# Attention scores with each head in its own 64-row half of TensorE

**Trace summary.** The page is one execution under the profiler, slowest core; times in us unless marked ns, Lnnn a source line. Parts: engine busy times, 40 slices in busy tenths (PEclk is TensorE's granted clock), DMA queues, the critical chain, the costliest instruction groups (busy, mean ns, idle before and its releaser), DMA issues. The chain is left out here.

```text
span 794.7 us, 12422 instructions
## 1 busy us (share of the span) xinstructions
PE 617.1 (78%) x4106; PEld 494.5 (62%) x4106; DVE 420.7 (53%) x1016; ACT 293.4 (37%) x691; POOL 271.1 (34%) x253
## 2 busy tenths in 40 slices
PE   4799689999406379799879979998579978999840
PEld 3598579888305256467556736655459866998730
DVE  6734934544284566555744627451673394444426
ACT  3426125545201025334442525246233512555520
POOL 3447257777309200100000000000244635777730
PEclk9879879999858589999989988999677898999985
DMA  7324013343436904451615260500132301333346
GB/s 239 91 72 137 1 47 107 113 160 106 140 133 210 152 12 160 81 81 40 178 21 80 80 160 14 68 2 1 36 109 63 100 1 47 107 101 101 107 144 232
DMA packets 50597, 76.18 MB, mean 96 GB/s; under 512 B 6528, under 2 KB 28896, under 8 KB 50528
## 3 DMA queue, kind: packets, MB, share of 16 engines
q1 hardware_dynamic: 42352, 54.74, 26.5%
q0 software_dynamic: 7808, 20.61, 8.4%
q10 hardware_dynamic: 384, 0.13, 0.1%
HBM read 46.23 MB, written 29.10 MB: 95 GB/s over the span
## 5 line engine op out<-in xcount | busy, mean ns | idle before, releaser
L1491 DVE TENSOR_REDUCE peak<-psum 128x1 f32<-128x128 f32 (+3 forms) x256 | 112.4, 484 | 86.3 <-PE psum L1309 81.7
L1306 PE MATMUL psum<-kx,qx 127*128 127x256 f32 (+2 forms) x256 | 89.9, 411 | 17.5 <-DMA qx<-extended_qk 16.4
L1228 ACT ACTIVATE probs<-psum 128x896 f32<-128x896 f32 x64 | 58.7, 918 | 52.5 <-PE psum L1333 52.4
L1330 PE MATMUL psum<-qx,kx 128*128 128x512 f32 (+1 forms) x128 | 45.1, 436 | 22.3 <-DMA qx<-neg_peak 18.8
L430 POOL TENSOR_TENSOR b_wglo<-raw,b_wghi 128x704 fp32r<-128x704 f32 x1 | 1.7, 1681 | 173.1 <-ACT b_wghi L493 173.1
L1306 PEld LDWEIGHTS psum<-kx,qx 127*128 127x128 f32 x256 | 47.3, 206 | 20.2 <-issue 16.6
L1191 POOL TENSOR_TENSOR x<-x,bo 128x1024 f32<-128x1024 f32 (+1 forms) x4 | 9.4, 2341 | 131.8 <-DVE xt L162 131.8
L1309 PE MATMUL psum<-mask_b,ident_b 128*128 128x128 bf16 x256 | 49.8, 237 | 0.0
L450 POOL DMA_INDIRECT mixed<-a_xt,a_put x39 | 38.9, 998 | 13.9 <-issue 8.5
L450 POOL DMA_INDIRECT mixed<-b_xt,b_put x39 | 38.5, 988 | 13.9 <-issue 9.8
L444 POOL DMA_INDIRECT a_xt<-normal,a_take x39 | 37.9, 972 | 14.1 <-issue 10.3
(11 more groups left out here) (328 smaller groups left out, 1916.7 us busy)
## 6 DMA issues: line engine op xcount, KB each, us to landing
extended_qk<-qkhi SPq DMA_DIRECT2D x32, 256.0 KB, 2.3
kx<-extended_qk SPq DMA_DIRECT2D x16, 384.0 KB, 9.0
qx<-extended_qk SPq DMA_DIRECT2D x16, 384.0 KB, 10.5
extended_qk<-qklo SPq DMA_DIRECT2D x16, 256.0 KB, 2.0
raw<-in_wg SPq DMA_DIRECT2D x16, 176.0 KB, 2.4
raw<-in_wu SPq DMA_DIRECT2D x16, 176.0 KB, 2.6
raw<-in_wd SPq DMA_DIRECT2D x16, 176.0 KB
x<-in_x SPq DMA_DIRECT2D x4, 512.0 KB, 6.4
```

What stands on the lines that cost most here:

```text
L1228: nc.scalar.activation(pr[:, off[0]:off[2]], psum[:, BANK_EARLY[s % 2]:BANK_EARLY[s % 2] + 2, :] .rearrange("p a c -> p (a c)")[:, 0:off[2 ...
L1306: pe.matmul(psum[:, bank, col:col + keys], qx[u][0:PEAK_ROW, t * UH + j, i * P:(i + 1) * P], kx[u][0:PEAK_ROW, j, 0:keys], start=col == 0, ...
L1330: pe.matmul(psum[:, bank + i, 0:S - i * P], keys(i), queries(i), start=True, stop=False, skip_group_check=True)
L1491: last = nc.vector.reduce_max(peak[:, at:at + 1], psum[:, ring[m % len(ring)], col:col + (i + 1) * P], AX_X)
```

**Timings so far.**

| what | before |
|---|---|
| time, median of 3 | 799.88 us |
| the profiled execution | 796.52 us, span 794.7 us |
| mean granted TensorE clock | 0.885 |
| attention's stretch in the span | about 239 to 565 us |
| TensorE matmul busy | 617.1 us (78%), 4106 matmuls |
| VectorE busy | 420.7 us (53%) |
| ScalarE busy | 293.4 us (37%) |
| max pass on TensorE, L1306 | 256 matmuls, 89.9 us |
| exp pass on TensorE, L1330 and L1343 | 128 matmuls each, 45.1 and 31.5 us |
| masks of the max pass, L1309 | 256 matmuls, 49.8 us |
| maxima on VectorE, L1491 | 256 reductions, 112.4 us |

**Task.**

```python
qkv = x @ Wqkv.T + b_qkv
q, k, v = jnp.split(qkv, 3, axis=-1)
...
scores = jnp.einsum('bqhd,bkhd->bhqk', q, k) * scale
bias = alibi_bias(H, S, x.dtype)
scores = scores + bias[None, :, None, :]
causal = jnp.tril(jnp.ones((S, S), dtype=bool))
scores = jnp.where(causal[None, None, :, :], scores, jnp.asarray(-1000000000.0, dtype=x.dtype))
p = jax.nn.softmax(scores, axis=-1)
ctx = jnp.einsum('bhqk,bkhd->bqhd', p, v).reshape(B, S, D)
return ctx @ Wout.T + b_out
```

**Patch.** Both heads of a pair now also share `qx`, each in its own 64 rows, so that the zeros are gone, and each half has its own row of ones (`kx`) and of peaks (`qx`). The matmuls of a head's scores read 63 rows (max pass) or 64 rows (exp pass) of its half. `both_early` and `both_late` issue a max pass of head k and an exp pass of head k + 1, which lies in the other half, by turns, and then the masks of both, which stay 128-row products. The order of the pieces is reversed (`PIECES`): tile 3 first, tiles 0 and 1 last. The peaks are placed by two DMAs instead of one.

```diff
...
 HPT = P // HD
 UH = HPT // 2
 ALIBI_ROW = 3 * HD
-PEAK_ROW = P - 1
+PEAK_ROW = P // 2 - 1
 
 
 def rows_of(f):
...
 
 
         kx = [sb(f"kx{u}", [P, UH, S], F32R) for u in range(2)]
-        qx = [sb(f"qx{u}", [P, 2 * UH, S], F32R) for u in range(2)]
+        qx = [sb(f"qx{u}", [P, UH, S], F32R) for u in range(2)]
         vx = sb("vx", [P, TT, H, 2 * HD], F32)
         peak = sb("peak", [P, P], F32)
         neg_peak = sb("neg_peak", [2 * UH * TT, P], F32R)
...
             return psum[:, BANK_M + n % 2 if is_first(b) else BANK_CTX, :]
 
 
-        PIECES = (((0, 0), (1, 256)), ((2, 0),), ((3, 0),))
+        PIECES = (((3, 0),), ((2, 0),), ((0, 0), (1, 256)))
         SMALL = (2 + TT) * 16
         ALL = range(len(PIECES))
         UP = 2 * UH * len(PIECES)
         PARTS = ((0, 1, 0), (0, 0, 1))
         EXTEND = 2 * 2 * 16
         STORED = 3 * 4 * 16
-        PLACED = 16
+        PLACED = 2 * 16
+        half_of = lambda t: slice((P // 2) * t, (P // 2) * (t + 1))
         U2 = 2 * UH
 
         def head(u, k):
...
                     feats = slice(UH * HD * u, UH * HD * (u + 1))
                     for t in range(2):
                         rows = slice((P // 2) * t, (P // 2) * t + ALIBI_ROW)
-                        for dst, n in ((kx[u][rows], 2 + t), (qx[u][rows, t * UH:(t + 1) * UH], t)):
+                        for dst, n in ((kx[u][rows], 2 + t), (qx[u][rows], t)):
                             sp.dma_start(dst.bitcast(F32), extended_qk[n, feats].rearrange("(h d) g c -> (d g) h c", d=HD))\
                                 .then_inc(extended[u], 16)
 
                 store(0)
                 sp.wait_ge(split_stored, STORED)
                 for u in range(2):
-                    sp.wait_ge(aug_loaded[u], 5 * 16)
+                    sp.wait_ge(aug_loaded[u], 6 * 16)
                     extend(u)
 
                 def body(b, ahead):
...
                     pool.memset(qx[u][:, :, :].bitcast(F32), 0.0).then_inc(zeroed, 1)
                     pool.wait_ge(zeroed, 2 * u + 2)
                     own = slice(u * UH, (u + 1) * UH)
-                    pool.dma_start(kx[u][PEAK_ROW:, :, :], aug_in[0][2:3, own, :]).then_inc(aug_loaded[u], 16)
                     for t in range(2):
+                        peak_row = slice((P // 2) * t + PEAK_ROW, (P // 2) * t + PEAK_ROW + 1)
+                        pool.dma_start(kx[u][peak_row, :, :], aug_in[0][2:3, own, :]).then_inc(aug_loaded[u], 16)
                         rows = slice((P // 2) * t + ALIBI_ROW, (P // 2) * t + ALIBI_ROW + 2)
                         pool.dma_start(kx[u][rows, :, :], aug_in[t][0:2, own, :]).then_inc(aug_loaded[u], 16)
-                        pool.dma_start(qx[u][rows, t * UH:(t + 1) * UH, :], aug_in[t][2:4, own, :]).then_inc(aug_loaded[u], 16)
+                        pool.dma_start(qx[u][rows, :, :], aug_in[t][2:4, own, :]).then_inc(aug_loaded[u], 16)
                 pool.wait_ge(small_loaded, SMALL)
 
                 def add_bias(b):
...
 
                 def place(u, n):
                     act.wait_ge(neg_done, n)
-                    act.dma_start(qx[u][PEAK_ROW:, :, :].bitcast(F32).rearrange("p h (i c) -> p (h i) c", c=P),
-                                 neg_peak[:, :].bitcast(F32)).then_inc(peak_placed, 16)
+                    for t in range(2):
+                        peak_row = slice((P // 2) * t + PEAK_ROW, (P // 2) * t + PEAK_ROW + 1)
+                        act.dma_start(qx[u][peak_row, :, :].bitcast(F32).rearrange("p h (i c) -> p (h i) c", c=P),
+                                      neg_peak[t * UH * TT:(t + 1) * UH * TT, :].bitcast(F32)).then_inc(peak_placed, 16)
 
                 def exps(b, s):
                     pr = probs[:, s % (2 * HG), :]
...
                                  [(wqkv[0][:, k, 2 * D:3 * D], wqkv[1][:, k, 2 * D:3 * D]) for k in range(KD)],
                                  True, True).then_inc(v_done, 1)
 
-                def max_scores(u, q, k, pieces):
+                def wait_ring(u, q, m):
+
+                    ring = banks_m(u, q)
+                    if m >= len(ring):
+                        pe.wait_ge(piece_max, q * UP + m + 1 - len(ring))
+                    return ring[m % len(ring)]
+
+                def max_score(u, k, bank, i, col):
 
                     t, j, _ = head(u, k)
-                    for n in pieces:
-                        piece, m = PIECES[n], len(PIECES) * k + n
-                        ring = banks_m(u, q)
-                        if m >= len(ring):
-                            pe.wait_ge(piece_max, q * UP + m + 1 - len(ring))
-                        bank = ring[m % len(ring)]
-                        for i, col in piece:
-                            keys = max(256, (i + 1) * P)
-                            pe.matmul(psum[:, bank, col:col + keys], qx[u][0:PEAK_ROW, t * UH + j, i * P:(i + 1) * P],
-                                      kx[u][0:PEAK_ROW, j, 0:keys], start=col == 0, stop=False, skip_group_check=True)
-                        for i, col in piece:
-                            last = pe.matmul(psum[:, bank, col + i * P:col + (i + 1) * P], ident_b[:, :], mask_b[:, 0, :],
-                                             start=False, stop=True, skip_group_check=True)
-                        last.then_inc(piece_done, 1)
+                    rows = slice((P // 2) * t, (P // 2) * t + PEAK_ROW)
+                    keys = max(256, (i + 1) * P)
+                    pe.matmul(psum[:, bank, col:col + keys], qx[u][rows, j, i * P:(i + 1) * P], kx[u][rows, j, 0:keys],
+                              start=col == 0, stop=False, skip_group_check=True)
+
+                def max_diagonal(k, bank, i, col):
+
+                    return k % 2, psum[:, bank, col + i * P:col + (i + 1) * P], 0
+
+                def add_masks(*places):
+
+                    last = {}
+                    for t, out, which in places:
+                        last[t] = pe.matmul(out, ident_b[:, :], mask_b[:, which, :], start=False, stop=True,
+                                            skip_group_check=True)
+                    return last
+
+                def max_scores(u, q, k, n):
+
+                    bank = wait_ring(u, q, len(PIECES) * k + n)
+                    for i, col in PIECES[n]:
+                        max_score(u, k, bank, i, col)
+                    for i, col in PIECES[n]:
+                        last = add_masks(max_diagonal(k, bank, i, col))
+                    last[k % 2].then_inc(piece_done, 1)
 
                 def turn_peak(q):
                     pe.wait_ge(piece_max, q * UP + UP)
                     pe.transpose(psum[:, BANK_M, 0:P], peak[:, :], ident[:, :]).then_inc(peak_turned, 1)
 
-                def operands(s):
+                def exp_score(s, i):
 
                     u, k = s // U2, s % U2
                     t, j, _ = head(u, k)
-                    return lambda i: kx[u][:, j, i * P:(i + 1) * P], lambda i: qx[u][:, t * UH + j, i * P:S]
-
-                def scores_early(b, s):
-
-                    keys, queries = operands(s)
-                    bank = BANK_EARLY[s % 2]
+                    rows = half_of(t)
+                    keys = kx[u][rows, j, i * P:(i + 1) * P]
+                    if i < 2:
+                        pe.matmul(psum[:, BANK_EARLY[s % 2] + i, 0:S - i * P], keys, qx[u][rows, j, i * P:S], start=True,
+                                  stop=False, skip_group_check=True)
+                    else:
+                        pe.matmul(psum[:, BANK_LATE, (i - 2) * 256:(i - 1) * 256], keys, qx[u][rows, j, 2 * P:S],
+                                  start=i == 2, stop=False, skip_group_check=True)
+
+                def exp_diagonal(s, i):
+
+                    if i < 2:
+                        return s % 2, psum[:, BANK_EARLY[s % 2] + i, 0:P], 1
+                    at = (i - 2) * (256 + P)
+                    return s % 2, psum[:, BANK_LATE, at:at + P], 1
+
+                def wait_early(b, s):
+
                     if s >= 2:
                         pe.wait_ge(early_probs, b * H + s - 1)
-                    for i in range(2):
-                        pe.matmul(psum[:, bank + i, 0:S - i * P], keys(i), queries(i), start=True, stop=False,
-                                  skip_group_check=True)
-                    for i in range(2):
-                        last = pe.matmul(psum[:, bank + i, 0:P], ident_b[:, :], mask_b[:, 1, :], start=False, stop=True,
-                                         skip_group_check=True)
-                    last.then_inc(early_scores, 1)
-
-                def scores_late(b, s):
-
-                    keys, queries = operands(s)
+
+                def wait_late(b, s):
+
                     if s >= 1:
                         pe.wait_ge(late_probs, b * H + s)
+
+                def scores_early(b, s):
+
+                    wait_early(b, s)
+                    for i in range(2):
+                        exp_score(s, i)
+                    for i in range(2):
```

(68 more changed lines are left out.)

**Effect.** The edit cost 9.3% of the run time.

The changed kernel takes 874.88 us (874.14 to 876.57, four runs) where the kernel before takes 800.14 us in the same session: a ratio of 1.0933, 95% interval 1.091 to 1.0957. It is 75 us slower, and the time lies outside the range.

The account below looks back on a forecast made before the run. The prediction took TensorE as almost never idle, with VectorE right behind it as the floor of heads without preparation. Its terms summed as 799.9 - 2 + 6.6 + 0.4 = 805 us, range 796 to 819 for 8 in 10.

Parts of the forecast that it names:

- the switches: Three times per head, between 64-row scores and 128-row masks; expected to eat part of 4.5 us, leaving 2 us.
- Do the halves overlap?: In the scores, a pass of one head overlaps a pass of the next in the array's other half; 2 us counted.
- a gain of 4.5 us: Heads without preparation of the next batch: at most 0.16 us on each of 28 heads, of which 2 us was counted.
- The other side that I allowed for: In the score stages, halves that don't overlap or dear switches would end the kernel above 815 us; no separate chance given.
- VectorE as the floor of 1.93 us: In heads without preparation, VectorE's four maxima take 1.93 us, and the head can't fall below that.
- The pace of 2.09 us a head: Time of a head without preparation before the change, taken from two heads and applied to 28.
- The longer chain of the heads with a projection: Where the next batch is prepared, each head 0.55 us longer; about four per batch in three batches, 6.6 us.
- The second placing of the peaks: Where the peaks are placed, by two DMAs instead of one: perhaps 0.4 us added.

**Why the prediction missed.**

The prediction was 805 us, in a range of 796 to 819; the kernel took 874.9. The direction was right, the size was not, because one term was absent from the sum: TensorE's granted clock.

**The main cause.** Scores that use half the rows leave TensorE's granted clock at 1.2 GHz, or let it fall there from 2.4 GHz, in most of the score stages. The step that failed is that every product and every head was priced at the pace of the kernel before, with the switches as the only loss on TensorE. With all else of the change kept and the scores given all 128 rows again, zeros and all, the kernel took 806.5 us, so the tiling costs 68 of the 75 us. In the tiled kernel a joint stage (the max pass of one half of the heads beside the exp pass of the other) had 0.50 from 348 to 376 us, and a head took 3.26 us there, against 1.95 us in the same stage with all rows. The clock is at least 1.05 of these 1.31 us, an estimate: the same instructions took 2.21 us a head where the clock was still 1.00, in a stage that leaves the max pass one PSUM bank fewer. By that share some 55 of the 68 us or more are the clock. Compared stage by stage, the tiled kernel lost 5.5 to 10.7 us to the full-row one in every stage whose clock had fallen, and gained 0.6 us (33.5 for 34.1 us) in the one that kept the full clock. That half-used rows do this without any switch was shown by two kernels with the masks left out: one with both passes in the same half and one with all rows had 0.50 and 1.00 in the joint stage and took 820.0 and 783.1 us, one run each. That overlap starves TensorE of columns was refuted: with both passes in the same half, one behind the other, TensorE was busy for 32.0 of 32 us, the clock stayed at 0.50, and the kernel took 932.4 us.

The Trainium skill ("TensorE: Matmul & The Clock Gate", Part 1) says that the clock is set by how busy TensorE has been lately, and that half speed is the default which activity lifts. The two levels are those seen here; but busy time as the profile counts it isn't what lifts the clock, since 28.0 busy of 28 us had 0.50.

**Do the halves overlap?** The prediction counted on it from the column strips of the context products. Right: paired passes start within 0.01 us of each other. The Trainium skill ("TensorEngine Tiling (Array Packing)", Tiling Modes) says that tiles run in parallel and that a change of tiling mode drains the engine. The trace agrees with the first; the longer gaps below fit the second, though no run shows the drain by itself. The last batch's stage u = 1 has the full clock both with the tiling and with all rows. There the three groups of scores of a head take, from their first pass to their first mask, 0.43, 0.37 and 0.43 us instead of 0.56, 0.46 and 0.59 with all rows: 0.38 us won. From the first mask to the next scores it takes 0.30, 0.35 and 0.33 us instead of 0.29, 0.26 and 0.21, waits for VectorE among them: 0.22 us lost. So at full clock the gaps at the masks take back over half of what the overlap won, and a head is 2.21 us instead of 2.37, but hardly less than the 2.24 us of the kernel before. I had priced the switches as a part of a gain of 4.5 us; against the kernel before they left next to nothing of it (0.03 us a head), and that only at the full clock. The other side that I allowed for, above 815 us if the halves don't overlap or the switches are dear, has the switches in it, but not the clock.

**VectorE as the floor of 1.93 us.** Wrong in size. That was its time with the short waits between pieces; with the masks left out and all rows, VectorE took 28 maxima in 11.33 us without a gap, 1.62 us a head. Nor did it bind in the joint stage at half the clock, where TensorE was busy for 28.0 of 28 us; over the kernel VectorE waited 142.8 us for the masks, 81.7 us before. The pace of 2.09 us a head was counted for 28 heads; seven of them, those of the last batch's u = 1, took 2.24 us before.

**The longer chain of the heads with a projection.** The step was that the reversed pieces put the 512-wide maximum ahead of the split and leave the narrow ones in the chain, 0.55 us more per head. Right, and somewhat too small: from projection to projection 4.45 us instead of 3.81, and 4.43 us with the tiling undone, so it is the order and not the tiling. With the tiling undone the three stages that prepare a batch grew by 9.3 us together, where 6.6 were priced. Order and issue together cost 7.0 us by that run (806.5 against 799.5), near the 5 us of the prediction's whole sum, while the 21 heads of u = 0 without preparation gained 0.14 us each there.

**The second placing of the peaks.** Priced at 0.4 us; the exposed wait for the placed peaks went from 18.8 to 15.4 us, so no loss is seen.

**Still open.** Whether the clock follows the number of rows at work or the row-tiled mode as such was not told apart; the paired passes, which fill both halves at once, held a full clock in one stage, but lost it in others and never lifted a halved one. How the 68 us split between the clock and the rest is an estimate. Nor was a tiled kernel tried whose masks lie in the same halves as the scores.

**What to carry to other kernels.**

Before work is packed into a part of the systolic array, ask what the saved work does to the granted clock: zeros in the unused rows cost TensorE nothing here that it needed, and they kept it at 2.4 GHz. Price a switch of tiling against the overlap that it interrupts (here the gaps cost 0.22 us of the 0.38 us that a head won), and consider grouping the products so that a switch is paid once and not three times in 2 us; that was not tried here. Compare a head's time only between stages that give it the same buffers and the same clock. Where pieces are reordered, follow every in-order engine that takes them: the piece that its program takes ahead of a critical operation may have become the widest.

**What the runs showed of the hardware.**

- The granted clock was 0.50 over whole stages in which TensorE was never idle (28.0 of 28 us, and 32.0 of 32 us), when its scores used 63 or 64 rows; with 127 or 128 rows, half of them multiplying zeros, it rose to 1.00 about 6 us after the stage's first scores and stayed there.
- Paired passes in both halves kept a full clock for 15 us (579 to 595 us) but never regained it: a stage in which they began at 0.50 stayed there for 28 us.
- Matmuls in the two row halves start 0.00 to 0.01 us apart. With all rows in use and the masks made in four column strips, six changes of tiling and fourfold mask instructions made a head 0.74 us longer (2.69 for 1.95 us), and the clock stayed at 0.50 for the 21 us of a stage with max passes alone.
